# Masks, query scaling and the placing of expert work in a fused attention and expert kernel on eight cores

### What is the reference?

```python
xn = layernorm(x)                                  # x: 4 x 4096 x 1024
q = rope(rmsnorm(split(xn @ Wq.T + bq)))           # 16 heads of 64
k = rope(rmsnorm(split(xn @ Wk.T + bk)))
v = split(xn @ Wv.T + bv)
pattern = square((q @ k.T) / 64) * causal          # no softmax
s = xn + (pattern @ v) @ Wo.T
logits = xn @ gate_w.T + gate_b                    # 8 experts, top 2 kept
g = silu(sum_e softmax(top2(logits))[e] * (xn @ expert_w[e] + expert_b[e]))
out = x + s * g
```

### What was edited?

The rows of x that a core does not own as queries are ordered so that each such key block lies one before the own block of the same place. A query block then sees all of that key block, so that no mask is needed on it; for the even cores the first of them wraps round to the last block of the sequence, and its value factors are multiplied by zero (`rtab[:, 127]`). The diagonal mask is applied by DVE as a multiplication of 128 columns per head on the way from PSUM, with the rest copied, so masked steps are always DVE's; GpSimd's mask multiplications and the choice of GpSimd for a square are gone. Queries are multiplied by their RMS factor in the first stage, by DVE, in two instructions of 128x512 per tile before the store, and the factors' store, their reloads and the multiplication of `pz` are gone; `pz` is copied by ACT or DVE. The half tiles of experts are cut in pieces of 3, 3 and 2 matmuls. A host-side plan with fixed costs per instruction decides which engine takes a step, which PSUM buffer it uses, and where the pieces stand, ahead of or behind the value matmuls of a group. `LAG` goes from 4 to 6, `pat` from 6 to 8 buffers, `yst` from 2 to 3, and the wait for an earlier add on the same half of `ysum` moves from ACT or DVE to GpSimd. Loads of keys and values are issued by SP in place of ACT.

```diff
-CH_FROM, CH_TO = 84, 276
+CH_FROM, CH_TO = 92, 278
+T_COST, MM_COST, PAIR_FIXED, PAIR_COL = 0.58, 0.2275, 0.055, 0.000417
...
-            n_own = 4 * (qg + 1)
-            for kn in range(2 * n_own):
-                j, par = kn % n_own, kn // n_own
+            for kn in range(8 * (qg + 1)):
+                j, par = kn // 2, kn % 2
                 p = j - 4 * qg
                 shapes.append((w, qg, kn, j + RCO * par, max(0, 128 * p),
-                               par if p >= 0 else None))
+                               p >= 0 and par == 0))
     NST = len(shapes)
     NB = NST // 2
-    LAG = 4
+    LAG, NPAT = 6, 8
...
-    credit, c = 0.0, 0
-    for b in range(CH_FROM, NB):
-        credit += NCH / (CH_TO - CH_FROM)
-        if c < NCH and (credit >= 1 or (b in z_of and credit > -1)):
-            chunk_at[b].append(c)
-            credit -= 1
-            c += 1
-    first_y = max(b for b in range(NB) if chunk_at[b]) + 6
-    group_of = {c: b for b in range(len(chunk_at)) for c in chunk_at[b]}
+    pieces = []
+    for c in range(NCH):
+        if chunks[c][0] == "T":
+            pieces.append((c, 0, KI))
+        else:
+            pieces += [(c, 0, 3), (c, 3, 6), (c, 6, KI)]
+    NP = len(pieces)
+    def plan():
+        pe = act = dve = 0.0
+        ready, freed, av_end, z_end = {}, {}, {}, {}
+        who, z_who, chunk_who = [], {}, {}
+        slot, held = [], [None] * 3
+        at = [([], []) for _ in range(NB + LAG // 2)]
+        done, chunk_end, credit = 0, 0.0, 0.0
+        left = 2 * (CH_TO - CH_FROM)
+        def fill(b, half, until):
+            nonlocal pe, act, dve, done, chunk_end, credit, left
+            if b < CH_FROM or done == NP:
+                return
+            credit += (NP - done) / max(left, 1)
+            left -= 1
+            while done < NP and (credit >= 1 or (pe + 0.1 < until and
+                                                 credit > -2)):
+                c, lo, hi = pieces[done]
+                if lo == 0 and chunk_end > pe and credit < 2:
+                    break
+                pe = max(pe, chunk_end if lo == 0 else 0.0)
+                turn = chunks[c][0] == "T"
+                pe += T_COST if turn else MM_COST * (hi - lo)
+                at[b][half].append(done)
+                credit -= 1
+                done += 1
+                if hi == KI:
+                    by_a = max(act, pe + 0.3) + (1.02 if turn else 0.69)
+                    by_v = max(dve, pe + 0.3) + (0.69 if turn else 0.75)
+                    if by_a < by_v:
+                        act = chunk_end = by_a
+                        chunk_who[c] = "A"
+                    else:
+                        dve = chunk_end = by_v
+                        chunk_who[c] = "V"
+                    chunk_end += 0.1
+        for b in range(NB + LAG // 2):
+            if b < NB:
+                for i in (2 * b, 2 * b + 1):
+                    off, mask = shapes[i][4:6]
+                    cols = 512 - off
+                    k = min(range(3), key=lambda k: freed.get(held[k], 0.0))
+                    slot.append((k, held[k]))
+                    pe = max(pe, freed.get(held[k], 0.0))
+                    held[k] = i
+                    pe += PAIR_FIXED + PAIR_COL * cols
+                    go = max(pe + 0.33, av_end.get(i - NPAT, 0.0))
+                    by_a = max(act, go) + 0.18 + 0.00166 * cols
+                    copied = max(dve, go) + 0.16 + 0.00208 * cols
+                    if mask and cols > 128:
+                        copied += 0.17
+                    by_v = copied + 0.14 + 0.0011 * cols
+                    if mask or by_v < by_a:
+                        who.append("V")
+                        dve = by_v
+                        freed[i], ready[i] = copied + 0.1, by_v + 0.1
+                    else:
+                        who.append("A")
+                        act = by_a
+                        freed[i] = ready[i] = by_a + 0.1
+            if 2 * b >= LAG:
+                i = 2 * b - LAG
+                w, qg, kn = shapes[i][:3]
+                n = w * NQG + qg
+                need = max(ready[i], z_end.get(n - 1, 0.0) if kn == 0 else 0.0)
+                fill(b, 0, need)
+                for i in (i, i + 1):
+                    pe = max(pe, need if i % 2 == 0 else ready[i])
+                    pe += PAIR_FIXED + PAIR_COL * (512 - shapes[i][4])
+                    av_end[i] = pe + 0.3
+                if b in z_of:
+                    by_a = max(act, pe + 0.33) + 0.60
+                    by_v = max(dve, pe + 0.33) + 0.69
+                    z_end[z_of[b]] = min(by_a, by_v) + 0.1
+                    if by_a < by_v:
+                        act, z_who[z_of[b]] = by_a, "A"
+                    else:
+                        dve, z_who[z_of[b]] = by_v, "V"
+                fill(b, 1, min(freed.get(k, 0.0) for k in held))
+        assert done == NP
+        return who, slot, z_who, chunk_who, at
+    who_of, slot, z_who, ch_who, piece_at = plan()
...
-            who = min((by_a, "A"), (by_v, "V"), (by_g, "G"))[1]
-            if who == "A":
-                load["A"] = by_a
-            elif who == "V":
-                load["V"] = by_v
-            else:
-                load["V"], load["G"] = copied, by_g
-            if mask is not None:
-                load["G"] += 700
...
-    n_pool = np.cumsum([s[6] == "G" for s in steps])
-    n_mask = np.cumsum([s[5] is not None for s in steps])
...
-        pat = [sb2[:, 18432 + 1024 * i:19456 + 1024 * i] for i in range(6)]
-        rqb = [f32(sb2, 24576 + 1024 * i, 512) for i in range(2)]
...
+        def z_place(E, n):
+            w, qg = divmod(n, NQG)
+            if n < NZ:
+                if n >= 2:
+                    E.wait_ge(s_zout[n % 2], 16 * (n // 2))
+                return zst[n % 2]
+            E.wait_ge(s_mh, 2 * NTILE)
+            return zall[w][:, qg * 512:(qg + 1) * 512]
+        def wait_row_free(E, j):
+            if j >= 3:
+                E.wait_ge(s_yo[(j - 3) % 2], 16 * ((j - 3) // 2 + 1))
...
+            load_q(E, 0)
+            load_kv(E, 0)
+            for n in range(1, 4):
                 load_q(E, n)
-                load_rqb(E, n)
-            for n in range(2, 4):
-                load_q(E, n)
+            load_kv(E, 1)
             for b in range(len(chunk_at) + 2):
                 if b - 1 in start_of and start_of[b - 1] >= 1:
                     n = start_of[b - 1]
                     if n + 3 < NQ:
                         load_q(E, n + 3)
-                if b - 3 in start_of and 1 <= start_of[b - 3] < NQ - 1:
-                    load_rqb(E, start_of[b - 3] + 1)
+                if b - 4 in start_of and start_of[b - 4] % NQG == 0:
+                    w = start_of[b - 4] // NQG
+                    if w >= 1 and w + 1 < C2:
+                        load_kv(E, w + 1)
...
                 for eo in range(2):
-                    mm = E.matmul(p6[0:4, :], ones4[:, :],
+                    mm = E.matmul(p6[:, :], ones4[:, 4:132],
...
-            if i >= 3:
-                if steps[i - 3][6] == "A":
-                    E.wait_ge(s_act, int(n_act[i - 3]))
+            k, before = slot[i]
+            if before is not None:
+                if steps[before][6] == "A":
+                    E.wait_ge(s_act, int(n_act[before]))
                 else:
-                    E.wait_ge(s_cpy, int(n_cpy[i - 3]))
...
-            if mask is not None:
-                E.wait_ge(s_mask, int(n_mask[i]))
-            elif who == "A":
+            if who == "A":
                 E.wait_ge(s_act, int(n_act[i]))
-            elif who == "V":
+            else:
                 E.wait_ge(s_own, int(n_own_sq[i]))
-            else:
-                E.wait_ge(s_pool, int(n_pool[i]))
...
-            for b in range(len(chunk_at)):
-                if b < NB:
-                    pe_scores(E, 2 * b)
-                    pe_scores(E, 2 * b + 1)
-                if LAG <= 2 * b < NST + LAG:
-                    pe_av(E, 2 * b - LAG)
-                    pe_av(E, 2 * b - LAG + 1)
-                for c in chunk_at[b]:
...
+            for b in range(len(chunk_at)):
+                if b < NB:
+                    pe_scores(E, 2 * b)
+                    pe_scores(E, 2 * b + 1)
+                pe_pieces(piece_at[b][0])
+                if 2 * b >= LAG:
+                    pe_av(E, 2 * b - LAG)
+                    pe_av(E, 2 * b - LAG + 1)
+                pe_pieces(piece_at[b][1])
...
-            E.activation(rq2[k % 2][0:4, :], lnq[k % 2][0:4, :], AF.Exp,
-                         scale=-1.0).then_inc(s_rq, 1)
+                E.wait_ge(s_qm, 2 * (k - 1))
+            E.activation(rq[k % 2], lnq[k % 2], AF.Exp,
+                         scale=cst[:, 3:4]).then_inc(s_rq, 1)
...
+        def act_z(E, n):
+            w, qg = divmod(n, NQG)
+            E.wait_ge(s_av, first_step[(w, qg)] + last_kn[qg] + 1)
+            E.copy(z_place(E, n), pz[:, :]).then_inc(s_zc, 1)
...
```

(150 more changed lines are left out.)

140 lines of the change are left out of this document (53 added, 87 removed).

### What did one profiled run look like?

The page is one execution under the profiler, slowest core; times in us unless marked ns, Lnnn a source line. Parts: engine busy times, 40 slices in busy tenths (PEclk is TensorE's granted clock), DMA queues, the critical chain, the costliest instruction groups (busy, mean ns, idle before and its releaser), DMA issues.

```text
span 1225.3 us, 20750 instructions; the slowest of 8 cores (1190.9 to 1225.3 us)
## 1 busy us (share of the span) xinstructions
PE 951.8 (78%) x5784; PEld 375.2 (31%) x5784; DVE 730.5 (60%) x1007; ACT 611.4 (50%) x742; POOL 637.9 (52%) x622
## 2 busy tenths in 40 slices
PE   1849799999979468668887788768788779848896
PEld 0314343444434222223222232212223223212332
DVE  2535665759845258767665565436556446647686
ACT  3343544645533057657654455336455436547543
POOL 2323645545689443424556555536555645432398
PEclk9969999999989769979999999879999979978899
DMA  9974957619633589896456455534745546499076
GB/s 189 218 197 117 300 148 238 206 59 228 155 87 60 139 190 176 188 170 174 86 93 157 73 93 83 132 70 87 163 80 86 129 86 101 62 221 340 25 239 219
DMA packets 101082, 179.64 MB, mean 147 GB/s; under 512 B 16472, under 2 KB 52952, under 8 KB 96624
## 3 DMA queue, kind: packets, MB, share of 16 engines
q0 software_dynamic: 22256, 55.91, 28.7%
q1 hardware_dynamic: 71824, 96.45, 26.7%
q10 hardware_dynamic: 6896, 25.95, 6.7%
HBM read 136.48 MB, written 67.05 MB: 166 GB/s over the span
## 4 chain that ended last, share of the span: by engine, by line
PE 39%; DMA 15%; DVE 12%; issue 12%; POOL 8%; ACT 6%; SPq 6%; ACTq 1%; DVEq 0%; POOLq 0%
PE pbt L742 11%; PE p L579 6%; PE p L694 6%; PE p L715 6%; PE p L625 6%; DMA ysum<-s_sb,s_sidx 5%; DVE s_sb L1231 5%; DMA s_sb<-rq 4%; ACT s_sb L928 4%; POOL s_sb L1475 3%; DVE s_we L1062 2%; PE p L840 2%; DVE s_sb L1235 2%; DMA rq<-s_sb 2%; POOL s_we L1499 1%
## 5 line engine op out<-in xcount | busy, mean ns | idle before, releaser
L928 ACT ACTIVATE s_sb<-p 128x1024 bf16<-128x1024 f32 (+3 forms) x420 | 364.7, 918 | 257.6 <-PE p L694 254.9
L1475 POOL TENSOR_TENSOR s_sb<-s_sb,s_masks 128x256 bf16<-128x256 bf16 x256 | 181.9, 778 | 286.5 <-ACT s_sb L928 185.0
L1231 DVE CAST s_sb<-p 128x1024 bf16<-128x1024 f32 (+3 forms) x220 | 221.6, 1007 | 102.3 <-PE p L694 100.8
L694 PE MATMUL p<-s_sb 64*128 64x512 bf16 (+3 forms) x1280 | 207.1, 367 | 75.6 <-ACT s_sb L928 37.4
L715 PE MATMUL p<-s_sb 128*64 128x512 bf16 (+3 forms) x1280 | 198.5, 375 | 60.7 <-DVE s_sb L1249 22.6
L742 PE MATMUL pbt<-s_we,s_sb 128*128 x624 | 160.7, 404 | 30.7 <-issue 20.9
L579 PE MATMUL p<-s_we 128*128 128x512 bf16 x768 | 178.9, 389 | 6.4 <-DVE s_sb L1088 4.6
L1361 POOL DMA_INDIRECT ysum<-s_sb,s_sidx x78 | 126.2, 1618 | 69.1 <-DVE s_sb L1262 32.4
L1235 DVE TENSOR_TENSOR s_sb<-s_sb 128x1024 bf16<-128x1024 bf16 (+3 forms) x220 | 148.0, 673 | 23.3 <-DVE s_sb L1231 0.5
L625 PE MATMUL p<-s_we 128*128 128x512 bf16 x512 | 123.4, 397 | 6.4 <-DVE s_we L1062 6.4
L1418 POOL TENSOR_TENSOR s_sb<-s_we 128x512 bf16<-128x512 f32 x48 | 60.9, 1269 | 126.7 <-DVE s_we L1062 110.5
(11 more groups left out here) (109 smaller groups left out, 845.7 us busy)
## 6 DMA issues: line engine op xcount, KB each, us to landing
s_we<-x SPq DMA_DIRECT2D x48, 512.0 KB, 10.3
s_we<-we POOLq DMA_DIRECT2D x16, 1024.0 KB, 14.0
s_we<-rope SPq DMA_DIRECT2D x8, 1024.0 KB, 9.8
ksp<-s_sb SPq DMA_DIRECT2D x32, 256.0 KB, 7.6
vsp<-s_sb SPq DMA_DIRECT2D x16, 512.0 KB, 3.8
ysum<-s_sb ACTq DMA_DIRECT2D x4, 2048.0 KB, 23.7
s_sb<-ksp ACTq DMA_DIRECT2D x8, 1024.0 KB, 8.3
s_sb<-rq SPq DMA_DIRECT2D x64, 128.0 KB
```

What stands on the lines that cost most here:

```text
L694: mm = E.matmul(ptri[i % 3][:, u * 512 + off:(u + 1) * 512], kTw[w % 2][64 * u:64 * u + 64, kb * 128:(kb + 1) * 128], qT[n % 4][64 * u:64 ...
L928: E.activation(both_heads(pat[i % 6], off), both_heads(ptri[i % 3][:, :], off), AF.Square).then_inc(s_act, 1)
L1231: E.tensor_copy(P, both_heads(ptri[i % 3][:, :], off)).then_inc(s_cpy, 1)
L1475: E.tensor_tensor(B, B, masks[:, mask * 128:(mask + 1) * 128] .rearrange("p q -> p () q").broadcast_to([128, 2, 128]), ALU.mult).then_inc( ...
```

### How long did it take before?

| quantity | before |
|---|---|
| median of 3 runs | 1232.69 us (1231.21 to 1239.17) |
| span of the profiled execution, slowest core | 1225.3 us |
| PE busy | 951.8 us (78%) |
| PEld busy | 375.2 us (31%) |
| DVE busy | 730.5 us (60%) |
| ACT busy | 611.4 us (50%) |
| POOL busy | 637.9 us (52%) |
| mean granted TensorE clock, median of die 0 and of die 1 | 0.927 and 0.926 of full speed |

### What was expected?

The prediction saw no full engine in the middle stage, with in-order PE waiting for buffers, masks and scaled pz. Its terms, 36 + 50 - 5 = 81 us off 1232.7, gave 1152 us, range 1110 to 1195.

### What happened to the run time?

Change in run time: -5.7%.

The kernel after takes 1163.3 us (median of four runs), the kernel before 1234.2 us. One of the four runs after fell in a disturbed state (1235 us) and is left out of the ratio and, like such runs of the other kernels, of the medians from here on, which makes 1161.4 us of 1163.3. The ratio is 0.943, 95% interval [0.939, 0.947]: 66 to 76 us less, 71 by its middle.

What follows compares the result with a forecast made beforehand.

Steps and rivals of the forecast that it cites:

- the 86 us of the forecast: Middle stage: the forecast's two gains, 36 us from the multiplication of pz and 50 us from the expert region.
- The multiplication by reloaded query factors, about 36 us: Middle stage: PE's waits of 22.6 and 16.2 us for multiplied pz go, as a copy needs no DMA; about 36 us.
- Half of the 105 us of idle PE in the expert region: Roughly 565 to 1065 us: smaller expert pieces, longer lag and masks without GpSimd recover half the idle PE, 50 us.
- 20.2 us of waits for masks: PE's mask waits, placed in or near the expert region and counted within its idle PE time; 20.2 us.
- Early groups gain little: Early groups of the middle stage: little gain, because ACT and DVE already set their pace; no size given.
- The first stage loses 5 us to 32 multiplications on DVE: First stage: 32 added DVE multiplications at 686 ns, 22 us, of which perhaps 5 us reach the end.
- The way to a slower kernel: Middle stage: masked steps all on DVE, early pieces and serial ysum adds hold PE; about 1250 us, chance 0.04 slower.

### Why was the prediction right, and where not?

The main cause of the measured 71 us is that three hindrances went off PE's path in the middle stage, and that a part of the gain was given back. With the reloads of query factors, GpSimd's mask multiplications and the two-buffer limit on the adds to `ysum` all taken out of the kernel before (a third buffer, adds issued one group earlier), and the casts of expert weights (14 loads of 1 MB that GpSimd issues) kept spread in time, it took 1142.9 us, 90 us less. That run leaves factors and masks out of the result. The rest of the change (pieces of expert work, lag, the plan, the factors and masks done by DVE, loads of keys and values issued by SP) brings 1133.8 us, measured as the kernel after with spread casts. The casts bunched at the start of the middle stage, which the change does unasked, bring that back up by 27 us, to 1161.4.

The forecast was 1152 us, 81 us less, with a range of 1110 to 1195; the measured 1163.3 lies inside, 11 us above. That it came so near is in part luck: two misses went against each other. The gains were larger than the 86 us of the forecast, 97 us with the casts kept spread (the ratio 0.922), and a loss of 27 us was not in the sum. Step by step:

- **The multiplication by reloaded query factors, about 36 us.** Right in mechanism, and the size nearly so: taken out alone it gave 39 us, by the ratio 0.968 [0.965, 0.972]. Two waits of PE, 12.5 and 15.6 us long, stood behind loads of factors of 26.6 us each in the chain of waits. PE's waits for `pz` fell by 29 us, from 38.8 to 10.0. The forecast did not have that the wait for the first loads of the stage would fall too, from 22.4 us to 17.7; where the last few us came from stays open.
- **Half of the 105 us of idle PE in the expert region (first to last expert matmul), 50 us.** Right for the idle time, which fell by 52 us from 98, but the term left out PE's busy time, and the reasons were wrongly weighed. The region lost 75 us. The other 23 were busy time: 16 the same matmuls at a granted clock of 0.99 in place of 0.94, 7 of them 44 matmuls that now lie outside the region. The forecast put smaller pieces and the longer lag beside the masks; undone one at a time in the kernel after they cost 9 and 7 us, and the longer lag showed ahead of the region only (155.0 us from the first scores to the first expert matmul with it, 160.5 without). The masks alone, taken out of the kernel before, gave 39 us, and the third buffer with the earlier adds 30.
- **20.2 us of waits for masks.** PE's waits undersold the masks, and only 8.7 of the 20.2 us lay in the expert region, which lost 30 us without them. The forecast took the masks for a wait of PE alone. With them ACT also waited 15.2 us for earlier adds to `ysum`, which GpSimd issues, and without them not at all. They also slowed DVE: its 220 squares took 148.0 us in the kernel before and 129.1 with the masks taken out, and a square of 128x256 fell from 478 ns to 292. With the third buffer and the earlier adds alone, masks kept, the squares stayed at 148.0 us. What part of the 39 us is due to this was not measured.
- **Early groups gain little.** Right but for the reloads: from the first scores to the first expert matmul it took 143.5 us in the kernel before, 143.7 with the masks taken out, and 132.8 with the reloads taken out.
- **The first stage loses 5 us to 32 multiplications on DVE.** It lost nothing: the last projections ended at 409 us against 411. The price of one was wrong, however: 1.46 us (median) in place of the 0.69 us of a similar row, some 47 us in sum. That row has one operand in PSUM, and the new multiplications have both in SBUF and each ran beside a GpSimd instruction. DVE's busy share between 200 and 300 us went from 70% to 88% and stayed off PE's path.
- **What was not foreseen: the casts.** The step that failed is the one that read GpSimd's mask work only as a cost. It also held the 14 loads of expert weights apart (casts of 1 MB each), as they stood in GpSimd's queue between masks that wait for squares: from 441.8 to 546 us. Without masks GpSimd issued all 14 within 7.6 us, from 413.6 us on, and SP issued the first loads of queries, keys and values from 415.2 us on. The loads of keys and values took 43 and 52 us in place of 9 and 12 with the casts spread, and the first scores came 21 us later. A store of z took 41.8 us and stopped ACT, and behind it PE, for 14 us; with the casts spread that wait was still 9 us. One added wait per cast took 27 us off.
- **The way to a slower kernel** (a fixed plan that misjudges the engines) did not come about: PE's longest single waits in the expert region, next to a 7.6 us stretch of issue that both kernels have, are 1.3 us.

On the casts, the Trainium skill, "DMA: Bandwidth & Descriptors", section "Issuing engines are not separate DMA queues", says that transfers started by different engines run on the same 16 DMA engines and interleave. This case's trace agrees: SP's loads of keys took 8.8 us to landing with GpSimd's casts spread and 43.2 us among them.

### What carries over to other kernels?

An instruction in an engine's queue may be pacing what stands behind it. Before work is taken off an engine, list what else it issues, prefetches above all, and give them a wait of their own that names the progress they should follow.

An engine's wait for a slow partner shows only the part of the delay that ends last. Here waits of 20.2 us stood for masks that were worth 39. Look also at what the partner does to a third engine: a group of instructions whose mean time changes with another engine's work, as DVE's squares did (478 ns and 292 for one form), is a cost that no wait names.

Three parts that meet in one in-order queue gave 39, 39 and 30 us alone and 90 together. In the kernel after, giving back only the third row buffer cost 5 us, within the noise. So price such parts together, and do not hold the finer placing of work for the cause until it is undone alone: here it was 9 us of 71.

### What did the runs show of the hardware?

DVE's f32 multiplication of 128x512 with both operands in SBUF took 926 to 1756 ns, while one of the same size with one operand in PSUM (L1181) took 628 to 693. This is the source view of the query multiplication in the kernel after:

```profile
L1168 DVE TENSOR_TENSOR s_sb<-s_we,s_sb x32: 926/1455/1756, 82.1 to 255.7; 128x512 bf16<-128x512 f32 x32
```

and these are stretches of its timeline, of DVE and then of POOL:

```profile
187.22 2.95 DVE L1168 TENSOR_TENSOR s_sb<-s_we,s_sb 128x512 bf16<-128x512 f32 x2
```

```profile
186.68 2.94 POOL L1521 TENSOR_TENSOR s_we<-s_we 128x512 f32<-128x512 f32 x2 [0.89 <-DVE s_we L1135]
```

Both engines worked at once, for 2.95 and 2.94 us, each on two instructions; all 32 of these multiplications ran beside a GpSimd instruction. The Trainium skill, "SBUF — State Buffer", section "SBUF: two separate sides", describes a port pair of SBUF that DVE and GpSimd share and that one of them holds for a whole instruction, a DVE instruction with two SBUF inputs among the cases when GpSimd reads SBUF. DVE's squares in the kernel before agree with that. Of 35 squares of 128x256 with both operands in SBUF, the three that ran with GpSimd idle took 293 ns (median), and the 32 beside it 522; with GpSimd's masks taken out the mean of all 35 was 292. For the multiplications of 128x512 no run took GpSimd's work away.

The granted clock rose as PE idled less. In the expert region it was 0.94 with PE idle for 98 of 486 us, and 0.99 with 46 of 411. So shorter waits paid a second time, about 16 us in busy time. The two did not go strictly together: with two row buffers in the kernel after the clock there was 0.97 with PE idle for 52 of 423 us.
